# Expert weights for all partitions by DMA through DRAM, and the second scaling on GpSimd

## The chip, the cores and the metric

One core of one Trainium2 chip runs the whole kernel. The metric is the time of one execution in microseconds, read on the device; lower is better. The engines are PE (TensorE, matrix products into PSUM banks), DVE (VectorE), ACT (ScalarE), POOL (GpSimd) and SP (SyncE, which here only issues DMAs). Each works through its own instructions in order, and they meet by semaphores.

## What is computed

Two blocks on an input of 16 x 64 tokens with 128 features, all in f32. Each block is a gated cross-attention and a gated feed-forward network. The last of the four parts is the one that matters here, a mixture of 8 experts of which each token takes two:

```
scores = sigmoid(xf @ gate_w.T)                 # 1024 tokens x 8 experts
_, sel = top_k(scores + expert_bias, 2)         # two experts a token
routed = xf[tok_idx] * scores_sorted[:, None]   # the token scaled by its score
for e in range(8):
    h = silu(routed @ w1[e].T) * (routed @ w3[e].T)
    out_r = out_r + where(expert_ids == e, h @ w2[e].T, 0)
shared = silu(xf @ sw1.T) * (xf @ sw3.T) @ sw2.T
out_r  = out_r * scores_sorted[:, None]         # scaled by the score again
out    = shared.at[tok_idx].add(out_r)
```

The kernel runs every expert over all tokens, with a weight `cw[token, expert]` that is the score of the token where the expert is one of its two, and zero elsewhere. The token is multiplied by the weight ahead of the gate product (`w1`), and by the weight a second time ahead of the product with `w3`: this stands for the second scaling of the result, and zero weights drop out.

## The kernel before

The 1024 tokens are 8 tiles (`T`) of 128, taken in two halves `g` of four tiles, so 512 tokens. All tensors lie in SBUF with either tokens or features in the partitions. Work is cut into steps such as `G.0.3`. Four lists at the head of the file, one for each engine, give the order of the steps as it is executed, and a fifth gives the PSUM bank, or banks, of each PE step. Each step waits for what it needs (`need`, `wait_ge`) and announces itself (`done`). Ahead of a PE step stands a wait for the step that empties its bank (`EMPTIED`). As every engine works in order, a step that waits holds up whatever stands behind it in its list.

The steps around the change, with the lines of the profile (the matrix products share the helper at line 904, transposes the one at line 900, so the profile shows them by shape and tiles):

- `pv1.t`, `P1T.u`, `y1.t`: the end of the second attention: products with the values, transposes of the probabilities, output projection. ACT evicts them (`oT1_out`, `P1T_out`); DVE adds the residual (`x3.t`, L833) and takes statistics (`stats3.t`).
- `xT3.g`: the normalized tokens, transposed to features x tokens; `xT3_out` on ACT. `gate.g`: the router's scores. `gsig` on ACT.
- `router.g`, DVE, L841 to L858: 12 small instructions in a chain. The eighth (L852) gives `cw`; the last four cut it in three bf16 parts, `cs`, 24 columns.
- `cwT.g`, PE, L1098: four bf16 transposes of `cs`, so that the weights lie as rows; `cwT_out` (L626) copies them to SBUF as `cwT`, 24 rows x 512 tokens.
- `cwb.g.e`, PE, L1103, 8 experts x 2 halves: a bf16 product of 512 columns with a 24-row selection matrix `sel`. It adds the three parts of the row of expert e and leaves it in all 128 partitions of a PSUM bank. `sel` and the bf16 identity are made by POOL in `consts2`.
- `xs.g.e`, DVE: two instructions, `xs` = tokens x weight (L873) and `xs2` = `xs` x weight (L874), both with the weight read from PSUM. Each result has three buffers.
- `G.g.e` = `w1` times `xs`, `U.g.e` = `w3` times `xs2`, e = 0 being the shared expert without scaling. ACT: `silu` of G (L638). DVE: `hid` = silu x U (L884). `f1.g.e`: the product with `w2`, summed over e in two banks; `out.g.k` (L892) and then the output DMA of SP (L368).

The f32 product of 512 columns shows as two matmul records, that of 128 columns in `f1`, `y1` likewise as two.

Of the kernel before, what the change touches and what calls it, by code (L numbers as in the profile page):

```python
# [17 lines left out]
    kT1_out.0.1 kT1_out.0.2 kT1_out.0.5 kT1_out.0.4 kT1_out.0.0 gates kT1_out.0.3 kT1_out.0.7 kT1_out.0.6 kT1_out.1.7
    kT1_out.1.1 v1_out.3.0 lnT_out.0 v1_out.6.1 v1_out.2.1 cnT_out.0 kT1_out.1.6 sq.3 sq.2 sq.0 sq.1 lnT_out.1
    cnT_out.1 v1_out.5.1 kT1_out.1.2 sq.4 sq.5 qkT0_out.2 sq.7 qkT0_out.3 qkT0_out.1 qkT0_out.0 sq.6 v0_out.2  # L20
    qkT0_out.4 exp0.0 qkT0_out.5 exp0.1 qkT0_out.6 qkT0_out.7 v0_out.1 P0T_out.0 kT1_out.1.4 v0_out.0 P0T_out.1 exp0.2
    oT0_out.0.0 oT0_out.0.1 exp0.3 v1_out.0.0 P0T_out.2 v0_out.3 kT1_out.1.5 v1_out.1.1 kT1_out.1.3 v1_out.7.1 ln1.0
    v1_out.7.0 P0T_out.3 v1_out.0.1 v1_out.5.0 oT0_out.1.1 oT0_out.1.0 v1_out.6.0 xqT_out.0 yb.0.1 yb.0.0 ln1.1
    silu0.0.1 silu0.0.3 v1_out.4.0 silu0.0.2 silu0.0.0 v1_out.2.0 xqT_out.1 v1_out.4.1 yb.1.1 silu0.1.2 yb.1.0
    silu0.1.1 silu0.1.0 silu0.1.3 kT1_out.1.0 v1_out.1.0 v1_out.3.1 xT1_out.0 qT1_out.0.5 qT1_out.0.0 qT1_out.0.2
    qT1_out.0.6 qT1_out.0.7 qT1_out.0.1 qT1_out.0.4 qT1_out.0.3 xT1_out.1 qT1_out.1.7 qT1_out.1.2 exp1.2 qT1_out.1.4
    qT1_out.1.3 exp1.0 qT1_out.1.5 qT1_out.1.6 exp1.3 P1T_out.2 exp1.1 qT1_out.1.1 P1T_out.0 qT1_out.1.0 exp1.4 exp1.6
    P1T_out.3 exp1.7 P1T_out.1 oT1_out.1.0 oT1_out.1.1 oT1_out.0.0 P1T_out.6 oT1_out.0.1 exp1.5 P1T_out.7 exp1.11
    exp1.10 oT1_out.3.0 P1T_out.4 oT1_out.3.1 exp1.8 P1T_out.5 exp1.9 P1T_out.11 oT1_out.2.0 oT1_out.2.1 P1T_out.8
    exp1.12 P1T_out.9 P1T_out.10 exp1.13 exp1.14 oT1_out.5.0 oT1_out.5.1 oT1_out.4.0 P1T_out.12 exp1.15 oT1_out.4.1  # L30
    P1T_out.13 P1T_out.14 xT3_out.0 P1T_out.15 oT1_out.6.0 oT1_out.6.1 gsig.0 oT1_out.7.1 oT1_out.7.0 cwT_out.0
    silu.0.0 silu.0.1 silu.0.3 xT3_out.1 silu.0.4 gsig.1 silu.0.2 silu.0.6 cwT_out.1 silu.1.0 silu.0.5 silu.0.8
# [1139 lines left out]
```

## Time and profile before

| | us |
|---|---|
| time, median of 3 runs (lowest, highest) | 200.36 (200.31, 200.74) |
| the profiled execution | 200.57 |
| its span, first to last instruction | 198.8 |
| busy: PE, DVE, ACT, POOL | 190.4, 141.6, 110.5, 64.0 |

The difference of 1.8 us between the profiled execution and its span lies ahead of the first and behind the last instruction. The rows further down are those of one execution. Starts are in microseconds from the start of the span. A PE record's duration reaches to the end of the matmul's pipeline, while the next one has already begun; what a matmul costs PE is the distance from start to start.

### The profile page before, as it was taken

To read this page: it belongs to the slowest core of one execution; us is meant where nothing else is said; L and a number is where in the kernel's file an instruction comes from. 1 tells how busy PE (TensorE), PEld (TensorE's weight loads), DVE (VectorE), ACT (ScalarE), POOL (GpSimd) and SP (SyncE) were. 2 spreads that over 40 slices of the span, in tenths; PEclk is the share of its full clock that TensorE was granted. 3 is DMA by queue.
4 is the path that set the end of the run, shared out by engine and by line. 5 is a ranking of instruction groups with operands and counts; after the bars stand their busy time and mean duration, and the time that the engine had idled before them with its cause. 6 is when DMAs were issued, how large, how long until landed. Compare 5 with 4: busy or idle time off the path is not lost.

```text
span 198.8 us, 5182 instructions
## 1 busy us (share of the span) xinstructions
PE 190.4 (96%) x2112; PEld 126.0 (63%) x2112; DVE 141.6 (71%) x352; ACT 110.5 (56%) x225; POOL 64.0 (32%) x78
## 2 busy tenths in 40 slices
PE   7999999998999999899999999999999999999993
PEld 4435788763645555436578999989555654756663
DVE  1598567842658798765899999875799775669523
ACT  2577887898689555554967778754342222212110
POOL 7877696355061054050334355630200000000000
PEclk9999999999999999999999999999999999999999
DMA  5991000000040000700000000000000000010001
GB/s 176 342 335 70 3 2 0 5 3 0 0 119 3 0 0 0 241 0 5 0 3 7 5 3 3 3 3 0 3 2 0 0 3 0 0 53 0 3 0 53
DMA packets 3657, 7.20 MB, mean 36 GB/s; under 512 B 369, under 2 KB 1874, under 8 KB 3634
## 3 DMA queue, kind: packets, MB, share of 16 engines
q1 hardware_dynamic: 2912, 5.82, 8.9%
q10 hardware_dynamic: 722, 1.06, 1.6%
q8 instruction: 17, 0.28, 0.6%
q14 instruction: 6, 0.05, 0.1%
HBM read 6.35 MB, written 0.52 MB: 35 GB/s over the span
## 4 chain that ended last, share of the span: by engine, by line
PE 80%; DVE 7%; ACT 6%; POOL 3%; issue 2%; DVEq 0%
PE bank L904 68%; PE bank L900 9%; ACT layer L529 2%; PE bank L909 2%; ACT xn L548 2%; DVE xn L651 1%; POOL rs L432 1%; DVE stats L669 1%; DVE x L748 1%; ACT L577 1%; POOL xb L451 1%; DVE x L798 1%; POOL rs L435 1%; PE bank L1031 0%; DVE conv_ws L716 0%
## 5 line engine op out<-in xcount | busy, mean ns | idle before, releaser
L638 ACT ACTIVATE yz<-bank 128x512 f32<-128x512 f32 x18 | 10.6, 597 | 36.5 <-PE bank L904 36.3
L904 PE MATMUL bank<-v,wc 128*128 128x512 f32 x64 | 30.3, 595 | 0.0
L473 POOL TENSOR_TENSOR layer<-layer,rr 128x512 f32<-128x512 f32 x16 | 16.5, 1045 | 24.4 <-DVE rr L825 24.4
L904 PEld LDWEIGHTS bank<-w,yz 128*128 128x128 f32 x144 | 18.3, 191 | 7.6 <-issue 6.5
L884 DVE TENSOR_TENSOR yz<-yz,bank 128x512 f32<-128x512 f32 x18 | 12.3, 685 | 10.8 <-PE bank L904 7.0
L904 PE MATMUL bank<-w,yz 128*128 128x128 f32 x144 | 19.9, 281 | 0.0
L904 PEld LDWEIGHTS bank<-v,wc 128*128 128x128 f32 x64 | 11.2, 191 | 9.2 <-issue 8.8
L900 PE MATMUL bank<-ident,layer 128*128 128x128 f32 x104 | 15.9, 280 | 0.7 <-POOL layer L468 0.6
L904 PE MATMUL bank<-ctxT,wc 96*128 96x512 f32 x32 | 15.3, 600 | 0.6 <-issue 0.6
L904 PE MATMUL bank<-xT,w_q 128*128 128x512 f32 x32 | 15.1, 603 | 0.7 <-issue 0.7
L904 PE MATMUL bank<-wc,ctxT 96*128 96x512 f32 x32 | 15.6, 596 | 0.0
L904 PE MATMUL bank<-w_o,layer 128*128 128x128 f32 x128 | 15.6, 277 | 0.0
L904 PEld LDWEIGHTS bank<-w_o,layer 128*128 128x128 f32 x128 | 14.8, 192 | 0.1
L900 PEld LDWEIGHTS bank<-ident,layer 128*128 128x128 f32 x104 | 11.3, 141 | 3.2 <-issue 2.1
L873 DVE TENSOR_TENSOR v<-xT,bank 128x512 f32<-128x512 f32 x16 | 10.9, 682 | 3.3 <-PE bank L904 3.3
L591 ACT ACTIVATE yz<-bank 128x512 f32<-128x512 f32 x16 | 9.5, 595 | 6.1 <-PE bank L904 5.9
L503 ACT ACTIVATE kT<-bank 128x512 f32<-128x512 f32 x16 | 9.7, 604 | 5.7 <-PE bank L904 5.7
L804 DVE TENSOR_REDUCE nm<-bank 128x8 f32<-128x512 f32 x16 | 10.5, 675 | 3.3 <-PE bank L904 3.3
L614 ACT ACTIVATE layer<-bank 128x512 f32<-128x512 f32 x16 | 8.9, 595 | 4.8 <-PE bank L904 4.8
L595 ACT ACTIVATE layer<-layer 128x512 f32<-128x512 f32 x16 | 10.1, 630 | 2.4 <-DVE layer L816 2.3
L874 DVE TENSOR_TENSOR v<-v,bank 128x512 f32<-128x512 f32 x16 | 11.0, 687 | 0.6
L816 DVE TENSOR_TENSOR layer<-bank,nm 128x512 f32<-128x512 f32 x16 | 10.8, 680 | 0.8 <-PE bank L900 0.4
(157 smaller groups left out, 374.9 us busy)
## 6 DMA issues: line engine op xcount, KB each, us to landing
wc<-in_w_dram SPq DMA_DIRECT2D x2, 576.0 KB, 4.3
w<-in_w_dram SPq DMA_DIRECT2D x1, 576.0 KB, 3.6
x<-in_x_dram ACTq DMA_DIRECT2D x2, 256.0 KB, 5.4
w<-in_w_dram SPq DMA_DIRECT2D x1, 512.0 KB, 8.3
w_q<-in_wq_dram SPq DMA_DIRECT2D x1, 512.0 KB, 9.8
w_o<-in_wo_dram SPq DMA_DIRECT2D x1, 512.0 KB, 10.5
out_dram<-xq SPq DMA_DIRECT2D x4, 128.0 KB, 1.8
ctxT<-in_ctxT_dram SPq DMA_DIRECT2D x2, 192.0 KB, 6.0
```

The source lines that it names most:

```text
L473: done(pool.tensor_tensor(e, e, rr1[:, u, :].unsqueeze(2).broadcast_to([P, C1, HD]), ALU.mult), *step)
L503: done(act.activation(kT1[:, g, c, :], ps("kT1", g, c)[:, :], ACT.Copy), *step)
L591: done(act.activation(qT1[:, g, c, :], ps("qT1", g, c)[:, :], ACT.Copy), *step)
L595: done(act.activation(E1[:, u % 4, :], E1[:, u % 4, :], ACT.Exp, scale=HD**-0.5), *step)
L638: done(act.activation(sl[:, i % 3, :], ps("G", g, e)[:, :], ACT.Silu), *step)
L804: done(dve.tensor_reduce(nm1[:, u, :], grouped(ps("S1", u // 2, n=u % 2)[:, :], HD), AX.X, ALU.max, negate=True), *step)
L816: done(dve.tensor_tensor(grouped(E1[:, u % 4, :], HD), grouped(ps("S1", u // 2, n=u % 2)[:, :], HD), nm1[:, u, :].unsqueeze(2).broadcast_t ...
L873: link(dve.tensor_tensor(xs[:, i % 3, :], xT3[:, half_tokens(g)], b[:, :], ALU.mult))
L874: done(dve.tensor_tensor(xs2[:, i % 3, :], xs[:, i % 3, :], b[:, :], ALU.mult), *step)
L884: done(dve.tensor_tensor(hd[:, i % 4, :], sl[:, i % 3, :], ps("U", g, e)[:, :], ALU.mult), *step)
L900: i = pe.transpose(out[0:n_out, n * P:(n + 1) * P], src, ident[:, :])
L904: return pe.matmul(out, lhsT, rhs, start=start, stop=stop, skip_group_check=True)
```

## The change

- `cwT.g` transposes `cw` itself in f32, 8 rows; the four instructions that cut it into bf16 parts, `identb`, `sel` and their making on POOL go. `cwT` is f32, 8 rows x 1024 tokens.
- All `cwb` products go. In their place SP writes the 8 rows of a half to a DRAM tensor `cw_d`, waits until they have landed, and then issues eight DMAs, each reading one row and writing it to all 128 partitions of `cwb[:, g, e - 1, :]` (256 KB each). `cwb` takes the memory of `kT1`, the keys of the attention just finished, so there is a buffer for each of the 16.
- `xs` is one DVE instruction and waits for its DMA; both of its inputs lie in SBUF. `xs2` becomes a step of POOL, which waits for `xs`. G waits for `xs` as before, U for `xs2`.
- All lists of steps and banks are new.

The ends of the lists, where the experts stand, and the code:

```diff
 PE (from the last pv1 steps to the second half)
-    P1T.12 pv1.4 y1.5 P1T.13 P1T.14 y1.4 xT3.0 P1T.15 pv1.6 gate.0 pv1.7 y1.6 y1.7 cwT.0 U.0.0 cwb.0.1 cwb.0.5 cwb.0.3
-    cwb.0.6 cwb.0.4 G.0.0 U.0.1 G.0.1 G.0.3 U.0.3 xT3.1 cwb.0.2 f1.0.0 G.0.4 gate.1 G.0.2 U.0.4 U.0.6 U.0.2 G.1.0
-    G.0.6 f1.0.1 cwT.1 cwb.0.8 f1.0.2 G.0.5 U.0.5 cwb.1.2 f1.0.3 cwb.1.4 cwb.1.1 cwb.0.7 f1.0.4 G.0.8 U.0.8 G.0.7
+    P1T.12 pv1.4 pv1.5 xT3.0 y1.4 P1T.15 gate.0 P1T.14 U.0.0 y1.5 P1T.13 cwT.0 pv1.7 pv1.6 G.0.0 y1.7 y1.6 G.0.2 G.0.1
+    U.0.2 G.0.5 G.0.3 U.0.5 f1.0.0 G.0.4 xT3.1 U.0.1 U.0.3 gate.1 U.0.4 G.0.7 f1.0.1 G.0.6 U.0.6 G.0.8 cwT.1 f1.0.2
+    G.1.0 U.1.0 U.0.7 f1.0.3 U.0.8 f1.0.4 G.1.1 G.1.2 U.1.1 G.1.3 G.1.5 U.1.3 G.1.6 f1.0.5 f1.0.6 U.1.6 f1.0.7 f1.1.0
...
 DVE
-    router.0 x3.6 stats3.6 x3.7 stats3.7 xs.0.1 xs.0.3 xnorm.3.1 hid.0.0 hid.0.1 xs.0.4 xs.0.2 hid.0.3 xs.0.6 router.1
+    x3.5 stats3.5 xs.0.1 xs.0.2 x3.7 hid.0.0 x3.6 stats3.7 xs.0.5 stats3.6 xs.0.3 hid.0.2 xs.0.4 xs.0.8 xnorm.3.1
+    xs.0.6 hid.0.1 xs.0.7 hid.0.3 hid.0.4 router.1 hid.0.5 hid.0.6 hid.0.7 xs.1.1 xs.1.2 hid.0.8 xs.1.4 xs.1.3 xs.1.5
...
 ACT
+    P1T_out.12 P1T_out.15 gsig.0 P1T_out.14 P1T_out.13 cwT_out.0 oT1_out.7.1 oT1_out.7.0 oT1_out.6.1 oT1_out.6.0
+    silu.0.0 silu.0.2 silu.0.1 silu.0.5 silu.0.3 xT3_out.1 silu.0.4 gsig.1 silu.0.7 silu.0.6 silu.0.8 cwT_out.1
...
 POOL
+    norm1.13 xs2.0.1 xs2.0.2 xs2.0.5 rstd.3.1 xs2.0.8 xs2.0.3 xs2.0.4 xs2.0.6 xs2.0.7 xs2.1.1 xs2.1.2 xs2.1.3 xs2.1.4
+    xs2.1.6 xs2.1.5 xs2.1.7 xs2.1.8
...
+            for g in range(2):
+                for t in tiles(g):
+                    need(sp, "S1", t)
+                need(sp, "cwT_out", g)
+                sp.dma_start(cw_d[:, half_tokens(g)], cwT[:, half_tokens(g)]).then_inc(s["cw_out"], 16)
+                sp.wait_ge(s["cw_out"], 16 * (g + 1))
+                for e in range(1, EN):
+                    sp.dma_start(cwb[:, g, e - 1, :], cw_d[e - 1:e, half_tokens(g)].broadcast_to([P, HN])
+                                 ).then_inc(s[f"in_cw{g}_{e}"], 16)
             out_v = out_d.rearrange("(t p) d -> p t d", p=P)
...
+                elif name == "xs2":
+                    g, e = a
+                    i = g * E + e - 1
+                    need(pool, "xs", g, e)
+                    if i >= 3:
+                        need(pool, "U", (i - 3) // E, (i - 3) % E + 1)
+                    done(pool.tensor_tensor(xs2[:, i % 3, :], xs[:, i % 3, :], cwb[:, g, e - 1, :], ALU.mult), *step)
...
-                    link(dve.tensor_copy(cs[:, tt, 0:8], cw[:, tt, :]))
-                    link(dve.tensor_tensor(cres[:, tt, :], cw[:, tt, :], cs[:, tt, 0:8], ALU.subtract))
-                    link(dve.tensor_copy(cs[:, tt, 8:16], cres[:, tt, :]))
-                    done(dve.tensor_tensor(cs[:, tt, 16:24], cres[:, tt, :], cs[:, tt, 8:16], ALU.subtract), *step)
...
-                    dve.wait_ge(*at["cwb", g, e])
                     if i >= 3:
                         old = ((i - 3) // E, (i - 3) % E + 1)
                         need(dve, "G", *old)
-                        need(dve, "U", *old)
+                        need(dve, "xs2", *old)
...
-                    b = ps("cwb", g, e)
-                    link(dve.tensor_tensor(xs[:, i % 3, :], xT3[:, half_tokens(g)], b[:, :], ALU.mult))
-                    done(dve.tensor_tensor(xs2[:, i % 3, :], xs[:, i % 3, :], b[:, :], ALU.mult), *step)
+                    wait(dve, s[f"in_cw{g}_{e}"], 16)
+                    b = cwb[:, g, e - 1, :]
+                    done(dve.tensor_tensor(xs[:, i % 3, :], xT3[:, half_tokens(g)], b, ALU.mult), *step)
...
-                        i = pe.transpose(out[0:24, m * HD:(m + 1) * HD].bitcast(bf16), cs[:, t, :], identb[:, :])
-                elif name == "cwb":
-
-                    g, e = a
-                    pe.wait_ge(*at["cwT_out", g])
-                    i = mm(out[:, :], sel[:, e - 1, :], cwT[:, half_tokens(g)])
+                        i = pe.transpose(out[0:E, m * P:(m + 1) * P], cw[:, t, :], ident[:, :])
...
-                        need(pe, "xs", g, e)
+                        need(pe, "xs" if name == "G" else "xs2", g, e)
```

## Rows read from the trace of the kernel before

**Rows 1.** Stretches: length; busy PE, PEld, DVE, ACT, POOL; clock; DMA share, GB/s.

```profile
0.00:140.00 140.00, 134.60 (x1857) 92.75 (x1858) 101.84 (x278) 96.58 (x202) 62.70 (x76) 1.00 0.15 47
140.00:195.60 55.60, 55.60 (x257) 33.16 (x255) 38.91 (x73) 13.90 (x23) 1.26 (x2) 1.00 0.02 6
```

**Rows 2.** The chain that ended last, in order of time: start, us, what.

```profile
157.53 37.88 PE bank L904 x180
```

**Rows 3.** Timeline of PE from 133 us: start, us, tiles, shape, count.

```profile
132.98 0.60 PE L900 MATMUL bank<-ident,layer 128*128 128x128 f32 x4
133.51 1.16 PE L904 MATMUL bank<-layer,v 64*64 64x64 f32 x64
134.60 1.06 PE L904 MATMUL bank<-w,xT 128*128 128x8 f32 x8
...
136.68 3.84 PE L904 MATMUL bank<-w_o,layer 128*128 128x128 f32 x32
140.45 0.39 PE L1098 MATMUL bank<-identb,cs 128*24 128x128 bf16 x4
140.77 1.13 PE L904 MATMUL bank<-xT,wc 128*128 128x512 f32 x2
141.83 1.25 PE L904 MATMUL bank<-cwT,sel 24*128 24x512 bf16 x5
143.01 1.12 PE L904 MATMUL bank<-xT,wc 128*128 128x512 f32 x2
143.97 3.60 PE L904 MATMUL bank<-v,wc 128*128 128x512 f32 x8
147.40 0.60 PE L900 MATMUL bank<-ident,xn 128*128 128x128 f32 x4
```

**Rows 4.** Timeline of PE from 157 us, around other products of the weights.

```profile
157.78 1.16 PE L904 MATMUL bank<-w,yz 128*128 128x128 f32 x8
158.77 1.88 PE L904 MATMUL bank<-v,wc 128*128 128x512 f32 x4
...
161.99 0.82 PE L904 MATMUL bank<-cwT,sel 24*128 24x512 bf16 x3
162.74 0.49 PE L904 MATMUL bank<-w,yz 128*128 128x128 f32 x2
```

**Rows 5.** Timelines of ACT and DVE around the router of the first half.

```profile
135.94 0.18 DVE L841 TENSOR_SCALAR sc<-ez 128x32 f32<-128x32 f32 x1 [2.32 <-ACT ez L622]
...
138.55 0.19 DVE L852 SCALAR_TENSOR_TENSOR cw<-rank,sc 128x32 f32<-128x32 f32 x1
...
140.88 0.59 ACT L626 ACTIVATE cwT<-bank 24x512 bf16<-24x512 bf16 x1 [2.98 <-PE bank L1098]
```

**Rows 6.** Costliest groups: out<-in, count, busy us, mean ns, idle before.

```profile
L473 POOL TENSOR_TENSOR layer<-layer,rr 128x512 f32<-128x512 f32 x16 | 16.5, 1045 | 24.4 <-DVE rr L825 24.4
...
L873 DVE TENSOR_TENSOR v<-xT,bank 128x512 f32<-128x512 f32 x16 | 10.9, 682 | 3.3 <-PE bank L904 3.3
...
L451 POOL TENSOR_TENSOR xb<-x,rows 128x512 f32<-128x512 f32 x4 | 5.0, 1275 | 8.8 <-DVE x L798 8.8
```

**Rows 7.** DMA issues: count, KB each, median us from issue to landing.

```profile
wc<-in_w_dram SPq DMA_DIRECT2D x2, 576.0 KB, 4.3
w<-in_w_dram SPq DMA_DIRECT2D x1, 576.0 KB, 3.6
...
out_dram<-xq SPq DMA_DIRECT2D x4, 128.0 KB, 1.8
ctxT<-in_ctxT_dram SPq DMA_DIRECT2D x2, 192.0 KB, 6.0
```

**Rows 8.** Timelines of DVE and POOL: one step beside a POOL step, and alone.

```profile
130.62 1.80 DVE L651 TENSOR_SCALAR xn<-x,mv,rs 128x128 f32<-128x128 f32 x4
...
130.79 1.05 POOL L473 TENSOR_TENSOR layer<-layer,rr 128x512 f32<-128x512 f32 x1 [0.78 <-DVE rr L825]
...
144.90 1.11 DVE L651 TENSOR_SCALAR xn<-x,mv,rs 128x128 f32<-128x128 f32 x4
```

More of the change, by code:

```diff
@@ L16 @@
+    f1.1.8 f1b.1
 """
 ACT = """
[L18 to L32, printed above, removed]
@@ L44 @@
[L44 to L47 removed]
+    stats.0.0 stats.0.1 cnorm.0 wabs xnorm.0.0 gq cnorm.1 xnorm.0.1 mask ssr.1 ssr.0 ssr.2 ssr.3 ssr.6 nqk.0 nqk.1
@@ L48 @@
+    xs.1.6 hid.1.0 hid.1.1 out.0.0 out.0.1 hid.1.3 hid.1.2 xs.1.8 xs.1.7 hid.1.4 hid.1.6 hid.1.5 hid.1.7 hid.1.8
+    out.1.0 out.1.1
 """
 POOL = """
-    consts0 consts2 rstd.0.0 biases rstd.0.1 consts1 xb.0.1 xb.0.0 rq.1 rq.0 rq.2 rq.3 norm0.0 norm0.1 wtap norm0.2
-    rstd.1.0 norm0.3 rstd.1.1 tap.0.1 tap.0.0 tap.1.1 tap.1.0 xb.1.0 rstd.2.0 xb.1.1 rstd.2.1 norm1.2 norm1.0 norm1.3
-    norm1.1 norm1.6 norm1.7 norm1.4 norm1.5 norm1.11 norm1.8 norm1.9 norm1.10 norm1.12 norm1.13 norm1.14 rstd.3.0
@@ L97 @@
            "qT1": "qT1_out", "S1": "sub1", "P1T": "P1T_out", "pv1": "oT1_out", "y1": "x3", "xT3": "xT3_out",
-           "gate": "gsig", "cwT": "cwT_out", "cwb": "xs", "G": "silu", "U": "hid", "f1": "out"}
+           "gate": "gsig", "cwT": "cwT_out", "G": "silu", "U": "hid", "f1": "out"}
 def results(step):
@@ L159, in build_program @@
         ident = sb("ident", [P, P])
-        identb = sb("identb", [P, P], bf16)
         onesf = sb("onesf", [P, P])
@@ L164, in build_program @@
         before = sb("before", [P, E, E])
-        sel = sb("sel", [24, E, P], bf16)
         idle = sb("idle", [P, 256], bf16)
@@ L205, in build_program @@
         cw = sb("cw", [P, T, E])
-        cres = sb("cres", [P, T, E])
-        cs = sb("cs", [P, T, 24], bf16)
-        cwT = sb("cwT", [24, T * P], bf16)
+        cwT = sb("cwT", [E, T * P])
+        cw_d = nc.dram_tensor("cw_rows_dram", [E, T * P], f32).ap()
         xn = sb("xn", [P, T, D])
@@ L250, in build_program @@
         sl = moe_b[:, 0:1536].rearrange("p (i n) -> p i n", i=3)
+        cwb = kT1
         hd = moe_b[:, 1536:3584].rearrange("p (i n) -> p i n", i=4)
@@ L391, in _ @@
                 elif name == "consts2":
-                    link(pool.memset(identb[:, :], 0.0))
-                    link(pool.affine_select(out=identb[:, :], in_=identb[:, :], compare_op=ALU.not_equal, fill=1.0,
-                                            base=0, pattern=[[-1, P]], channel_multiplier=1))
                     link(pool.memset(before[:, :, :], 1.0))
-                    link(pool.affine_select(out=before[:, :, :], in_=before[:, :, :], compare_op=ALU.is_gt,
-                                            fill=0.0, base=0, pattern=[[1, E], [-1, E]], channel_multiplier=0))
-                    i = pool.memset(sel[:, :, :], 0.0)
-                    for n in range(3):
-                        link(i)
-                        i = pool.affine_select(out=sel[:, :, :], in_=sel[:, :, :], compare_op=ALU.not_equal,
-                                               fill=1.0, base=-E * n, pattern=[[-1, E], [0, P]],
-                                               channel_multiplier=1)
-                    done(i, *step)
+                    done(pool.affine_select(out=before[:, :, :], in_=before[:, :, :], compare_op=ALU.is_gt,
+                                            fill=0.0, base=0, pattern=[[1, E], [-1, E]], channel_multiplier=0), *step)
                 elif name == "biases":
@@ L625, in _ @@
                     act.wait_ge(*at["cwT", a[0]])
-                    done(act.activation(cwT[:, half_tokens(a[0])], ps("cwT", a[0])[0:24, 0:256].bitcast(bf16),
-                                        ACT.Copy), *step)
+                    done(act.activation(cwT[:, half_tokens(a[0])], ps("cwT", a[0])[0:E, :], ACT.Copy), *step)
                 elif name == "silu":
```

66 lines of the change are left out of this document (38 added, 28 removed), and 9 rows, old and new, of the table PE_BANKS.

## The prediction

> **What bounds the kernel now.** I looked first at the stretches of the span. From 140 to 195.6 us PE is busy for the whole 55.6 us, while DVE is at 38.9, ACT at 13.9, POOL at 1.3 and the DMA engines at 2% [rows 1]. A busy PE need not be a PE that paces itself, as its records reach over each other, so I looked next at the chain that ended last: its final piece before the tail is 37.88 us of PE alone, without a step of another engine in it [rows 2]. So in this stretch each microsecond taken off PE's list is a microsecond of the kernel, and what is taken off DVE is worth nothing by itself. Ahead of 140 us PE lacks 5.4 us of being full (140.0 - 134.6) [rows 1]; that is where the order of the work could still gain or lose. The clock is at full speed in both stretches (1.00), the 2.4 GHz level, and nothing in the change makes PE idle for long, so I leave it out of the sum.
>
> The timeline of PE gives the prices, read from start to start. Eight records of G and U take 3.43 us (143.97 to 147.40), so one f32 product of 512 columns, two records, takes 0.86 us. A `pv1` takes 1.09 (133.51 to 134.60), two `y1` 3.77 (136.68 to 140.45) [rows 3], an `f1` of eight records 0.99 (157.78 to 158.77) [rows 4].
>
> **The change, part by part.**
>
> *The products `cwb`.* Sixteen go, all behind 140 us. Five in a row take 1.18 us (141.83 to 143.01) [rows 3], three 0.75 (161.99 to 162.74) [rows 4]; the record's own length is longer and is not the price. They stand in eight runs (5, 3, 2, 2 and four single ones), so 0.25 each with the step into and out of a run: 16 x 0.25 = 4.0 us off PE. Their banks come free too; PE was not waiting for banks here, so that counts nothing.
>
> *The transposes `cwT`.* Four bf16 ones take 0.32 us (140.45 to 140.77), four f32 ones 0.53 (132.98 to 133.51) [rows 3]. Twice 0.2: +0.4 us. The copy `cwT_out` is 0.59 us as before [rows 5], 512 columns again.
>
> *The router* loses four of twelve chained DVE instructions: from the start of its first to that of L852 it is 2.6 us [rows 5], and the rest is gone. PE has `P1T.14`, `U.0.0`, `y1.5` and `P1T.13` between `gate.0` and `cwT.0`: 0.53 + 0.86 + 1.9 + 0.53 = 3.8 us, which covers 2.6 + 0.2 and the way over ACT. Nothing. The removed making of `sel` and `identb` on POOL lies in the first microseconds, where PE waits for loads: nothing.
>
> *The way through DRAM, first half.* This is the new wait. I count from the end of `cwT.0` on PE. ACT has `P1T_out.13` in front of the copy; the copy started 0.43 behind the start of the transposes when nothing stood in front (140.88) [rows 3, 5], now about 0.75, so it ends 1.35 behind their start, 0.8 behind their end. Then the write of 16 KB: the outputs, 128 KB to DRAM, take 1.8 from issue to landing [rows 7]. Below that is something less for the size: I take 1.5, bounds 1.2 and 1.8. Then the read of a row into 128 partitions, 256 KB: between the 1.8 of 128 KB and the 3.6 of 576 KB [rows 7]; on the line between them it is 2.3, and 1.8 and 3.6 are the bounds. With 0.1 for each of two semaphores: 0.8 + 0.1 + 1.5 + 0.1 + 2.3 = 4.8 for the first row. The line gives 1.0 for each further 256 KB, so the second is there at 5.8, `xs.0.2` (0.68, L873, taken the same with both inputs in SBUF) [rows 6] ends at 6.55. PE meanwhile has `pv1.7`, `pv1.6`, `G.0.0`, `y1.7`, `y1.6`: 1.09 + 1.09 + 0.86 + 3.77 = 6.8, and only then `G.0.2`. Covered, by 0.2 us. If the read is at its upper bound, PE waits 1.1.
>
> *POOL's product.* `xs2` reads two tensors and writes a third, like L451, 1.27 us; the one in place, L473, takes 1.05 [rows 6]. DVE took 0.69, so U gets its input 0.6 later behind `xs` than before. `xs2.0.1` and `xs2.0.2` follow `xs.0.1` (done 5.5): 5.6 + 1.3 + 1.3 = 8.2, while PE reaches `U.0.2` at 6.8 + 1.7 = 8.5. Covered by 0.3. Later an expert costs PE 0.86 + 0.86 + 0.99 = 2.7 us, POOL 1.3 and DVE 0.68 + 0.69 = 1.4, so neither becomes the bound, with three buffers to run ahead.
>
> *What is queued behind the new waits.* Behind `xs.0.1` on DVE stand `xs.0.2`, `x3.7`, `hid.0.0`, `x3.6` and, through the statistics, the second half's `xT3.1`. From the start of `G.0.2` PE has seven products of 0.86 and one `f1`, 7.0 us, to `xT3.1`; `rstd.3.1` stands behind `xs2.0.5` on POOL, which needs `U.0.2` (2.6 behind that start) and takes 1.3; with 1.1 for `xnorm.3.1` [rows 8] 2.0 us are left for `rstd`. Covered. On SP the output DMAs stand behind the second half's rows, but `out.0.0` comes behind `f1.0.8`, long after them.
>
> *Second half.* `cwT.1` to the first row again 4.8, `xs.1.1` done at 5.5. PE has three `f1` and four G or U: 3.0 + 3.4 = 6.4. Covered by 0.8, and by the same reckoning not covered with a read at the upper bound (0.5 short).
>
> Since the covers are 0.2, 0.3 and 0.8 us wide and the bounds reach over them, I put 0.3 us of waits on each half: +0.6 (0 to 2.2).
>
> *The new orders* of all that lies ahead of 140 us: no row prices them. PE lacks 5.4 us there; part of it is the start, where it waits for loads. I take nothing, and 1.5 us either way as bounds.
>
> **The sum**, on the profiled execution: 200.57 - 4.0 + 0.4 + 0.6 = 197.6 us. Of its 200.57, 198.8 are the span and 1.8 lie around it, which stay. It stood 0.2 above the median of 200.36, so the median to expect is 197.4.
>
> **The rivals.**
>
> *The two multiplications get in each other's way.* For: `xnorm` of four instructions takes 1.11 us alone and 1.80 when a POOL product of 1.05 runs beside it [rows 8]; so DVE can be made to wait for POOL for a good part of such an instruction. Against: that is a tensor_scalar, and no row has a tensor_tensor with both inputs in SBUF beside POOL. Before, `xs` had one input in PSUM; now both lie in SBUF, and `xs2` runs beside the next `xs`. If they exclude each other, an `xs` that comes second starts up to 1.27 us late, an `xs2` up to 0.68. In the middle of a half the three buffers absorb it (0.68 + 1.27 = 1.95 against PE's 2.7 an expert). At the opening, where PE's list has G and U without `f1` between, it does not: `xs.0.2` behind `xs2.0.1`, then `xs.0.3` behind `xs2.0.5`, then `xs.1.2` behind `xs2.1.1`. Three times about 0.7 net of the covers: +2.1, so 199.5 us; the ends are +0.7 and four times 1.27 less 0.8, +4.3.
> The Trainium skill, page "SBUF — State Buffer", section "Who interferes with whom", states just this: a DVE instruction with two SBUF inputs contends with a GpSimd instruction that reads SBUF, since its second input comes through the shared read interface, and the second to start blocks until the first ends. Of this rule the trace shows only the tensor_scalar case, and it agrees there; by the rule this rival and not the forecast would come true.
>
> *The way through DRAM is slower than the cover: the kernel becomes slower than before.* Write and first read are 3.9 us in my sum. The two halves give up their covers of 0.2 and 0.8 and then pay in full; the gain of 3.0 is gone when the way is 2.3 us longer, at 6.2. For: a load of 192 KB landed after 6.0 us when others were in flight [rows 7]; eight rows of one half are in flight together, and all 128 reads of each go to the same 2 KB. Against: the DMA engines are at 2% here [rows 1], and the first row has nobody in front. With 6.0 for the read: +3.7 in each half less the covers, 6.4, of which 0.6 is counted: 203.2 us.
>
> *The new orders lose ahead of 140 us.* If PE lacks twice as much there, 5.4 more: 202.8 us. Or they gain: with 1.5 to 2 us of it recovered, 195.6 us.
>
> **How the numbers follow.** Forecast (small waits) 0.45; orders gain besides, 195.6, 0.08; the two products exclude each other, 199.5, 0.31; slow way, 203.2, 0.10; orders lose, 202.8, 0.06. A difference of 0.2% (0.4 us) is about what a measurement of this kernel can tell. The first two are faster throughout. Of the third 0.24 is faster, 0.04 within 0.4 us and 0.03 slower, for its ends are 198.1 and 201.7. Of the last two 0.01 is faster, 0.02 the same, 0.13 slower. So faster 0.78, same 0.06, slower 0.16. The range runs from 195.8, the lower part of the case with better orders, to 200.9, over most of the third case, and leaves out the last two.
>
> **What would show it.** No `cwb` records and a PE full from `G.0.2` on; a shorter stretch from `cwT.0` to the end by some 3 us. The wait of PE ahead of `G.0.2` and `G.1.1`, and whether a DMA or `xs` ended it, tells the way through DRAM; the landing times stand with the DMA issues. The duration of `xs` beside `xs2`, 0.68 or up to 1.9 us, and of `xs2`, 1.27 or more, tell the second rival; waits of PE for POOL at U too. The gaps of PE ahead of 140 us tell the orders. I am wrong if a broadcast row needs more than 3.6 us, or if the waits at the openings sum to more than 2.2 us.

## The result: slower, 203.8 us where 197.4 was forecast

The changed kernel takes 203.81 us in the median (203.08 to 206.05) where the kernel before took 200.55 on the same chip: ratio 1.0174, interval 1.0089 to 1.0259. The profiled execution took 203.08 us, with a span of 201.3. The sign was wrong, and the time lies outside the range of 195.8 to 200.9. The whole interval lies above 1, so the kernel is slower; that it is so by 2 per cent is not shown. Ratios come from the undisturbed executions alone and medians from all of them, so the two can differ by some tenths of a per cent; the differences in microseconds further down are worked out from the ratios.

The stretches of the changed kernel, with the columns of [rows 1]:

```profile
0.00:140.00 140.00, 132.72 (x1846) 91.53 (x1847) 100.75 (x272) 97.00 (x204) 57.02 (x70) 1.00 0.15 48
140.00:195.60 55.60, 49.79 (x236) 30.62 (x235) 32.41 (x53) 12.60 (x22) 22.92 (x18) 1.00 0.29 79
```

PE was full behind 140 us. Now it lacks 5.81 us there (55.60 - 49.79), and DVE and POOL both have less to do than PE. This is the whole term of the waits, forecast at 0.6. With it the sum is 200.57 - 4.0 + 0.4 + 5.8 = 202.8, near the 203.08 of the profiled execution. Ahead of 140 us PE lacks 7.3 us where it lacked 5.4; what the new orders are worth in all is measured below.

Five of PE's eight waits, from its timeline (start, us, product, and in brackets how long PE had been idle and what ended it); the other three are 0.22 us at 142.95, 0.66 at 158.10 and 0.68 at 177.36, and the eight sum to the 5.81:

```profile
145.30 2.25 PE L904 MATMUL bank<-v,wc 128*128 128x512 f32 x4 [0.37 <-POOL v L470]
148.53 1.96 PE L904 MATMUL bank<-v,wc 128*128 128x512 f32 x4 [0.98 <-DVE v L874]
...
153.34 0.63 PE L900 MATMUL bank<-ident,xn 128*128 128x128 f32 x4 [1.11 <-DVE xn L657]
...
169.72 2.86 PE L904 MATMUL bank<-v,wc 128*128 128x512 f32 x6 [0.51 <-DVE v L874]
173.86 2.82 PE L904 MATMUL bank<-v,wc 128*128 128x512 f32 x6 [1.28 <-DVE v L874]
```

L874 is now `xs`, L470 `xs2`, L657 `xnorm`. In the timeline of [rows 3] and [rows 4] no such bracket stands. All of the eight but one name DVE, so the chain of waits has to say what DVE waited for (start, us, what):

```profile
136.17 0.58 ACT cwT L633
136.82 1.47 DMA cw_rows_dram<-cwT
138.31 0.33 SPq L373
...
140.10 5.45 DMA kT<-cw_rows_dram
...
145.67 0.69 DVE v L874
...
146.70 1.69 DVE v L874
```

Two things stand in these lines. The fifth row, issued at 140.10, is there at 145.55, and `xs.0.5` starts at once: a wait for a row. Right behind it an `xs` takes 1.69 us, the next one 0.69. The timelines of DVE and then of POOL say why:

```profile
146.70 1.68 DVE L874 TENSOR_TENSOR v<-xT,kT 128x512 f32<-128x512 f32 x1
...
150.11 3.09 DVE L657 TENSOR_SCALAR xn<-x,mv,rs 128x128 f32<-128x128 f32 x4
153.21 0.69 DVE L874 TENSOR_TENSOR v<-xT,kT 128x512 f32<-128x512 f32 x1
154.87 0.69 DVE L884 TENSOR_TENSOR yz<-yz,bank 128x512 f32<-128x512 f32 x1 [0.97 <-PE bank L904]
```

```profile
146.57 1.26 POOL L470 TENSOR_TENSOR v<-v,kT 128x512 f32<-128x512 f32 x1 [1.33 <-PE bank L904]
...
150.63 2.48 POOL L470 TENSOR_TENSOR v<-v,kT 128x512 f32<-128x512 f32 x2 [1.04 <-PE bank L904]
154.92 2.49 POOL L470 TENSOR_TENSOR v<-v,kT 128x512 f32<-128x512 f32 x2 [1.80 <-PE bank L904]
```

An `xs` that meets an `xs2` takes 1.68 us instead of 0.69, and `xnorm.3.1`, which took 1.11 alone [rows 8], takes 3.09 beside two of them. The `hid` at 154.87 (L884), one input of which is in PSUM, takes its 0.69 beside POOL as ever. The groups of the page and its table of DMA issues put it together (out<-in, count | busy us, mean ns; then KB each, median us to landing):

```profile
L470 POOL TENSOR_TENSOR v<-v,kT 128x512 f32<-128x512 f32 x16 | 21.3, 1344 | 35.5 <-DVE v L874 24.0
...
L874 DVE TENSOR_TENSOR v<-xT,kT 128x512 f32<-128x512 f32 x16 | 14.4, 928 | 10.6 <-DMA kT<-cw_rows_dram 8.0
...
kT<-cw_rows_dram SPq DMA_DIRECT2D x16, 256.0 KB, 5.2
```

`xs` has a mean of 928 ns where the multiplication with one input in PSUM had 682 [rows 6]. So two causes were on the table, rows that come late and two engines that exclude each other, and a third, the new orders.

### The profile page after: what moved, and what is told of

Read it like the earlier page. It is cut to its first block, busy times and chain, and to the rows that moved or that the text cites. A ratio compares the mean times of both kernels' runs of the same rounds, so it can differ in the third digit from the quotient of the medians.

```text
span 201.3 us, 5162 instructions
## 1 busy us (share of the span) xinstructions
PE 185.2 (92%) x2096; PEld 124.1 (62%) x2096; DVE 135.2 (67%) x328; ACT 109.6 (54%) x225; POOL 79.9 (40%) x88
## 4 chain that ended last, share of the span: by engine, by line
PE 54%; DVE 16%; DMA 11%; POOL 5%; ACT 5%; issue 5%; SPq 2%; DVEq 0%
PE bank L904 45%; PE bank L900 8%; DMA kT<-cw_rows_dram 5%; DMA w<-in_w_dram 4%; DVE v L874 4%; DVE xn L657 3%; ACT layer L536 3%; DVE yz L692 1%; DMA cw_rows_dram<-cwT 1%; SPq L373 1%; POOL xb L451 1%; DVE yz L794 1%; POOL yz L462 1%; POOL rs L435 1%; ACT xn L555 1%
## 5 line engine op out<-in xcount | busy, mean ns | idle before, releaser
L904 PE MATMUL bank<-v,wc 128*128 128x512 f32 x64 | 31.9, 608 | 4.7 <-DVE v L874 4.3
L470 POOL TENSOR_TENSOR v<-v,kT 128x512 f32<-128x512 f32 x16 | 21.3, 1344 | 35.5 <-DVE v L874 24.0
L874 DVE TENSOR_TENSOR v<-xT,kT 128x512 f32<-128x512 f32 x16 | 14.4, 928 | 10.6 <-DMA kT<-cw_rows_dram 8.0
L884 DVE TENSOR_TENSOR yz<-yz,bank 128x512 f32<-128x512 f32 x18 | 12.0, 682 | 13.2 <-PE bank L904 8.1
L904 PEld LDWEIGHTS bank<-v,wc 128*128 128x128 f32 x64 | 10.3, 189 | 16.2 <-issue 11.7
L904 PE MATMUL bank<-w,yz 128*128 128x128 f32 x144 | 18.3, 276 | 0.0
L904 PE MATMUL bank<-wc,ctxT 96*128 96x512 f32 x32 | 16.3, 596 | 0.0
L900 PE MATMUL bank<-ident,layer 128*128 128x128 f32 x104 | 15.4, 277 | 0.1
L900 PEld LDWEIGHTS bank<-ident,layer 128*128 128x128 f32 x104 | 11.9, 143 | 3.6 <-issue 1.1
L904 PE MATMUL bank<-kT,yz 64*64 64x64 f32 x512 | 9.5, 220 | 2.8 <-issue 2.8
L904 PEld LDWEIGHTS bank<-kT,yz 64*64 64x64 f32 x512 | 8.4, 135 | 4.9 <-issue 3.4
```

What stands on the lines that cost most here:

```text
L470: done(pool.tensor_tensor(xs2[:, i % 3, :], xs[:, i % 3, :], cwb[:, g, e - 1, :], ALU.mult), *step)
L874: done(dve.tensor_tensor(xs[:, i % 3, :], xT3[:, half_tokens(g)], b, ALU.mult), *step)
L884: done(dve.tensor_tensor(hd[:, i % 4, :], sl[:, i % 3, :], ps("U", g, e)[:, :], ALU.mult), *step)
L900: i = pe.transpose(out[0:n_out, n * P:(n + 1) * P], src, ident[:, :])
L904: return pe.matmul(out, lhsT, rhs, start=start, stop=stop, skip_group_check=True)
```

## The experiments

Four parts can be taken apart: the products on PE that go, the new orders, the way through DRAM, POOL's multiplication. All ratios are to the kernel before on the same chip.

**POOL's multiplication.** The step `xs2` goes back from POOL's list into DVE's, at 16 places:

```diff
-    norm1.13 xs2.0.1 xs2.0.2 xs2.0.5 rstd.3.1 ...
+    norm1.13 rstd.3.1
...
+                elif name == "xs2":
+                    ...
+                    done(dve.tensor_tensor(xs2[:, i % 3, :], xs[:, i % 3, :], cwb[:, g, e - 1, :], ALU.mult), *step)
```

> The changed kernel with one part undone: the second multiplication is back on DVE (its own steps in DVE's list, weights still from SBUF by DMA through DRAM). Theory P (the DVE product with two SBUF inputs and the POOL product exclude each other): no product of DVE takes more than 0.70 us, xnorm.3.1 is back at 1.1 us, the waits of PE behind xs, xs2 and xnorm that are not a DMA's (some 3 us in the profile) go, and the time is 200.3 to 201.3 us against 203.8 of the changed kernel. Theory D (the way through DRAM is what costs): the rows land as late as before, and the time stays within 1 us of 203.8. Theory O (the orders ahead of the experts cost it): also about 203.8.

Measured: 201.70 us, ratio 1.0017 (0.9982 to 1.0051), 1.6 per cent below the changed kernel, and not told apart from the kernel before. Groups, mean ns in the last number before the second bar:

```profile
L881 DVE TENSOR_TENSOR v<-v,kT 128x512 f32<-128x512 f32 x16 | 11.0, 686 | 1.1 <-PE bank L911 1.0
L874 DVE TENSOR_TENSOR v<-xT,kT 128x512 f32<-128x512 f32 x16 | 10.7, 687 | 7.8 <-DMA kT<-cw_rows_dram 7.4
```

DVE has 32 multiplications of 0.69 where it had 16 of 0.93, and the kernel is faster. What DVE still waits for is rows. PE still waits 0.89 us where the fifth row is needed, at 149.49.

**Rows that don't have to be waited for.** A load of other data (rows of `w0`) stands in for the weights: the 16 rows come right behind the steps S1, and nothing is written to DRAM. Everything else is as in the changed kernel; the weights are other numbers.

```diff
-                need(sp, "cwT_out", g)
-                sp.dma_start(cw_d[:, half_tokens(g)], cwT[:, half_tokens(g)]).then_inc(s["cw_out"], 16)
-                sp.wait_ge(s["cw_out"], 16 * (g + 1))
                 for e in range(1, EN):
-                    sp.dma_start(cwb[:, g, e - 1, :], cw_d[e - 1:e, half_tokens(g)].broadcast_to([P, HN])
+                    sp.dma_start(cwb[:, g, e - 1, :], w0_d[8 * g + e:8 * g + e + 1, 28:540].broadcast_to([P, HN])
```

> The changed kernel without the wait for the weights: the 16 row DMAs read rows of a weight tensor from DRAM and are issued when the keys are no longer needed, long ahead of the experts; the write to DRAM is left out. So the experts are scaled by wrong weights; all else is as it was. Theory D: the openings of both halves run full, and the time falls by 3 to 4 us, to about 200.2. Theory P: only the DMA part of the waits goes (0.4 at G.0.2, 0.7 at G.1.1, and what row 5 was late, about 1), products of 1.3 to 1.7 us on DVE stay, and the time is 201.5 to 202.3. Theory O: 203 or more.

Measured: 205.22 us, ratio 1.0239 (1.0183 to 1.0296): no faster than the changed kernel, above the numbers of the theories of the rows and of POOL, and in the range of the third, the orders. The intervals of the two overlap, so that it is slower is not shown. The waits for rows are gone from PE's timeline; those that POOL makes are not:

```profile
156.60 0.63 PE L897 MATMUL bank<-ident,xn 128*128 128x128 f32 x4 [2.25 <-DVE xn L654]
...
176.37 2.82 PE L901 MATMUL bank<-v,wc 128*128 128x512 f32 x6 [1.27 <-DVE v L871]
```

So the 1.28 at 173.86 of the changed kernel, which stands there behind a row, comes without rows as well: there both causes fall on one wait. The same with both multiplications on DVE:

> Both of the above: rows that are there early (of a weight tensor, so wrong weights) and the second multiplication on DVE. If P and D together are all that costs the changed kernel its gain, PE is full from the first expert on and the time is 197.5 to 198.5. Theory O: the lists ahead of the experts cost something by themselves, and the time stays above 199.5.

Measured: 202.38 us, ratio 1.0052 (1.0022 to 1.0082): 3.8 us less by DVE's doing it, but still above the 197.5 to 198.5 expected of a kernel without these waits. By the number this is the theory of the orders; the next runs show that it is not the orders alone. And with the lists of the kernel before as well (its orders, less the steps `cwb`; an `xs2` behind each `xs` on DVE):

> The orders of the kernel before, with the 16 products taken out of PE's list and nothing else moved: rows from a weight tensor are loaded early (so wrong weights), both multiplications on DVE, four f32 transposes for four bf16. This prices the products alone. By the sum of the prediction: 200.55 - 4.0 + 0.4 = 197.0 us (196.7 to 197.6). If the products were covered by something else, for instance by DVE's pace, less: 198.5 or more. Against the run with the new orders and the same mechanism it says what the new orders are worth: theory O wants a difference of 2 us or more.

Measured: 200.69 us, ratio 0.9996 (0.9974 to 1.0018), with the products gone and no wait for a row. The expected 3.6 us were eaten somewhere, and little of it is where the rows are used: behind 140 us PE has two waits there, 0.34 and 0.57 us. The stretch in which they are loaded, with the columns of [rows 1], of this kernel:

```profile
100.00:120.00 20.00, 17.40 (x508) 15.13 (x506) 15.03 (x32) 11.97 (x22) 7.22 (x7) 0.91 0.38 109
```

and of the kernel before:

```profile
100.00:120.00 20.00, 19.95 (x592) 17.35 (x594) 18.74 (x41) 14.48 (x26) 8.58 (x9) 1.00 0.02 5
```

PE lacks 2.6 us in it, and the granted clock is 0.91, which means that part of the stretch went at the lower level of 1.2 GHz. The chain of this kernel has one piece there:

```profile
107.20 2.60 issue
```

PE stands in the middle of a run of 64x64 products (49 of 128 were done) and waits for no other engine. The loads began at 103.23 us. If they make this gap, they cost most of what they were meant to save. The next runs load a single 256 KB row at 56 us, 47 us earlier, and every expert uses it; so both the place and the size of the load (256 KB for 4 MB) change:

```diff
+            sp.dma_start(row1[:, :], w0_d[1:2, 28:540].broadcast_to([P, HN])).then_inc(s["in_cw0_1"], 16)
             sp.dma_start(w2[:, :, :], w2_d.rearrange("p (e d) -> p e d", d=D)).then_inc(s["in_w2"], 16)
...
-                    wait(dve, s[f"in_cw{g}_{e}"], 16)
+                    wait(dve, s["in_cw0_1"], 16)
```

**The products alone: old orders, one row, both multiplications on DVE.**

> As the run with the old orders and early rows, but a single stand-in row of 256 KB, loaded at about 50 us, serves all 16 products of each kind (so wrong weights); the 4 MB of row loads are gone. Theory F (fetch): in the runs with early rows PE stood still for 2.8 to 4 us in the middle of a run of 64 x 64 products near 106 us, with nothing to wait for, while the row loads filled the DMA engines, because its own instructions come by DMA and were queued behind them; afterwards its clock fell for a few microseconds. Without these loads that gap is under 0.5 us, the clock stays at 1.00, and the time is 196.7 to 197.5: the products are worth their 4.0 us less 0.4. Rival: the products were never worth it (their place in the list was covered), and the time stays above 199.

Measured: 197.62 us, ratio 0.9808 (0.9735 to 0.9881), 3.9 us below the kernel before (200.6 x 0.0192; 2.4 to 5.3 by the interval). The gap of 2.60 is down to 0.36: in 100 to 120 us PE is busy for 19.64 us. So the loads at that place were the cause of most of it, and the sixteen products less the dearer transposes are worth 3.6 within the interval, as the sum said.

**With the new orders.**

> The new orders with the same stand-in row for all (wrong weights) and the second multiplication on DVE: no way through DRAM, no product on POOL. What it takes more than the old orders with the same mechanism is the price of the new orders alone. Theory F also for the orders: they put S1 and pv1, the steps of 64 x 64 products, closer together, so PE uses up its instructions faster than they are fetched; gaps of about 1 us each stay near 105, 111 and 119 us, in which PE waits for nothing, and the time is 2.5 to 4 us above the old orders. Rival: those gaps were chance or came with the row loads, and the two are within 1 us.

Measured: 198.40 us, ratio 0.9837 (0.9761 to 0.9913): the new orders take some 0.6 us net, less than the intervals can tell from nothing, and not the 2.5 to 4 expected. They do have the flaw that was expected, which the chain shows in this kernel,

```profile
104.92 1.27 issue
...
118.23 1.34 issue
```

and in the changed one:

```profile
105.65 1.02 issue
...
111.37 0.62 issue
...
118.98 1.21 issue
```

Each is inside the products of one S1. The chain of the kernel before has no such piece there. Part of it may be won back elsewhere: over the first 90 us PE is busy for 86.3 us in the kernel with one row and the new orders, and for 85.0 in the kernel before.

**With the new orders and POOL's multiplication.** One edit further, `xs2` on POOL, still without any wait for rows:

> The same with the second multiplication on POOL, as in the changed kernel, and no way through DRAM. Theory P: DVE products of 1.3 to 1.7 us beside POOL, xnorm.3.1 of 3 us, and 2 to 3.5 us more than with DVE alone. If the two engines do not hinder each other, the same or slightly faster, since DVE is relieved.

Measured: 202.28 us, ratio 1.0044 (0.9998 to 1.0091). POOL's multiplication alone costs 4.2 us here (0.0207 x 200.6), more than the products gave. PE's three waits behind 140 us, at 153.05, 173.67 and 177.17, are 2.25, 1.28 and 0.67 us, 4.2 in sum; the run with one row and DVE alone has five small ones, 0.45 at most and 1.6 in sum. Its `xnorm.3.1`, with POOL's `xs2` from 149.84 for 2.48 us beside it:

```profile
149.89 3.01 DVE L649 TENSOR_SCALAR xn<-x,mv,rs 128x128 f32<-128x128 f32 x4 [0.93 <-POOL rs L427]
```

**The way through DRAM alone: old orders, both multiplications on DVE.** Write and reads are as in the changed kernel.

> The real way through DRAM and right weights in the old orders, both multiplications on DVE. PE has only U.0.0 and G.0.0 (1.7 us) between cwT.0 and the first product that needs a row, so it waits about 4 us there, and then for one row each 1.05 us. Theory D prices the way at 1.5 us for the write and 3.1 to the first row: 197.2 + 4.5 + 1 = about 202.5 us. If it lands under 200.5, the way is cheaper than I read it from the changed kernel.

Measured: 203.99 us, ratio 1.0114 (1.0038 to 1.019), 6.1 us above the run with one row, and 1.5 above the expected 202.5. The chain, and then PE's timeline, where the old orders leave two products, 1.7 us, to cover the way:

```profile
140.87 0.59 ACT cwT L632
...
141.54 1.45 DMA cw_rows_dram<-cwT
143.01 3.16 DMA kT<-cw_rows_dram
```

```profile
147.86 4.44 PE L910 MATMUL bank<-v,wc 128*128 128x512 f32 x5 [5.31 <-DVE v L880]
```

The way itself is 1.45 + 3.16 = 4.6 us, and PE is idle for 5.31. The five records behind it take 4.44 us, where four took 1.88 at full clock [rows 4]; the granted clock of 140 to 150 us is 0.76 in this kernel. So this idle PE pays twice, once for the wait and once for the lower clock behind it, and the second part was not in the expected sum.

**More cover.** The sum of the parts says that a version with the DRAM way, both multiplications on DVE and enough work in front of the first rows should beat both kernels. DVE's list is changed to match (`xnorm.3.1` ahead of `xs.0.4`, `xs.1.4` later), and the rows are read in the order in which DVE takes them.

```diff
-    ... pv1.7 pv1.6 G.0.0 y1.7 y1.6 G.0.2 G.0.1 U.0.2 G.0.5 G.0.3 U.0.5 f1.0.0 ...
+    ... pv1.7 pv1.6 G.0.0 y1.7 y1.6 f1.0.0 G.0.1 G.0.2 U.0.2 G.0.5 G.0.3 U.0.5 ...
...
-    ... U.0.8 f1.0.4 G.1.1 G.1.2 U.1.1 G.1.3 G.1.5 U.1.3 G.1.6 f1.0.5 f1.0.6 U.1.6 f1.0.7 f1.1.0 f1.0.8 ...
+    ... U.0.8 f1.0.4 f1.0.5 f1.0.6 f1.0.7 f1.0.8 G.1.1 G.1.2 U.1.1 G.1.3 G.1.5 U.1.3 G.1.6 U.1.6 f1.1.0 ...
...
-                for e in range(1, EN):
+                for e in ((1, 2, 5, 3, 4, 8, 6, 7), (1, 2, 3, 5, 6, 4, 8, 7))[g]:
```

> The changed kernel with both multiplications on DVE and more of PE's own work put between the transposes of the weights and the first products that need a row: f1.0.0 and G.0.1 stand ahead of G.0.2, and f1.0.5 to f1.0.8 ahead of G.1.1 (about 1.0 us and 4.0 us more cover). The rows are read in the order in which DVE takes them. Everything is computed. If the waits at the openings are only missing cover, the gaps of PE at 145 to 148 us (0.38 and 1.05) and 170 to 176 us (0.83, 0.40, 1.08, 0.40) of the run with both multiplications on DVE go to under 1 us in sum, and the time falls from 201.4 to 198.5 (197.8 to 199.5), below both kernels. Rival: the rows come too slowly for any order, 1.05 us each while DVE needs 1.37 an expert besides its hid steps, so the waits move to later G and U products and the time stays above 200.5.

Measured: 202.22 us, ratio 1.0024 (0.9989 to 1.006). This is in the range of the rival (above 200.5), but not for its reason. The waits for rows are gone, and three others have come, all made by my lists, as PE's timeline shows:

```profile
145.89 1.13 PE L911 MATMUL bank<-w,yz 128*128 128x128 f32 x8 [0.76 <-issue]
...
153.65 1.10 PE L911 MATMUL bank<-v,wc 128*128 128x512 f32 x2 [1.28 <-DVE v L874]
...
185.28 1.95 PE L911 MATMUL bank<-v,wc 128*128 128x512 f32 x4 [1.73 <-DVE v L881]
```

By the lists, `f1.0.0` stands right behind `y1.6`, whose bank it takes (the profile names no engine for this wait, and the next run, with the order changed, is without it); `G.0.4` waits for an `xs` that DVE has behind `xnorm.3.1`; and `U.1.4` for `xs2.1.4`, which DVE has behind the outputs of the first half, and those wait for `f1b.0`. The mended lists (the two outputs go forward on DVE as well):

```diff
-    ... y1.6 f1.0.0 G.0.1 G.0.2 ... G.0.4 xT3.1 U.0.1 ... f1.0.8 G.1.1 ... f1.1.1 f1b.0 U.1.2 ...
+    ... y1.6 G.0.1 f1.0.0 G.0.2 ... G.0.4 U.0.1 xT3.1 ... f1.0.8 f1b.0 G.1.1 ... f1.1.1 U.1.2 ...
```

> The run with more cover, mended where its profile showed PE waiting for the new lists and not for rows: G.0.1 ahead of f1.0.0 (gap of 0.93 us at 144.9), U.0.1 ahead of xT3.1 (1.45 at 151.8), and f1b.0 with its two outputs before the second half's products instead of ahead of U.1.2 (1.90 at 183.0). Everything is computed, both multiplications on DVE. If those gaps were only places in the lists, 3 to 4 us go: 198.5 in the median from 202.2. The gaps of PE at 105.5, 111.2 and 118.8 (1.22, 0.82, 1.99) that wait for nothing, and the lower clock behind the last, stay. Rival: DVE has three multiplications of 0.69 us an expert where two were, 2.1 us against PE's 2.7, and any list only moves the wait: above 200.

Measured: 198.05 us (197.56 to 198.53), ratio 0.9856 (0.983 to 0.9882): 2.9 us under the 200.92 of the kernel before on this chip, and the fastest version that computes everything. Two of the three waits are gone, 2.5 us of the 3.4 that the ratios of the two runs differ by. The one of 1.28 is still there, as the swap of `U.0.1` and `xT3.1` doesn't touch it. PE's timeline shows it, and the second opening running through:

```profile
151.66 1.96 PE L911 MATMUL bank<-v,wc 128*128 128x512 f32 x4 [1.28 <-DVE v L874]
...
166.66 4.63 PE L911 MATMUL bank<-w,yz 128*128 128x128 f32 x40
171.12 7.37 PE L911 MATMUL bank<-v,wc 128*128 128x512 f32 x16
```

The third run tries the same tail behind the old orders:

```diff
+    ... (the list before, to) y1.4 xT3.0 P1T.15 gate.0 U.0.0 pv1.6 pv1.7 cwT.0 G.0.0 y1.6 y1.7 f1.0.0 G.0.1 G.0.2 ...
```

> The same tail, but the lists of the kernel before up to xT3.0, then P1T.15, gate.0, U.0.0, pv1.6, pv1.7, cwT.0, G.0.0, y1.6, y1.7, f1.0.0, G.0.1: so the stretch of 64x64 products has its old order. By the theory that the old order keeps PE's instructions coming, the gaps at 105 to 119 us (about 3 us, and the clock that fell behind them) are gone; the cover ahead of G.0.1 is some 1.4 us shorter, so PE waits 0.5 to 1.5 us there. Sum: 200.6 - 3.6 (products) + 1 = 198, range 197 to 199.5, below both kernels, and with less spread than the runs with the new orders. Rival: the old order costs elsewhere what it gains there, and it equals the other run of this call within 0.5 us.

Measured: 198.94 us, ratio 0.9921 (0.989 to 0.9952). The gaps at 105 to 119 us are away, and PE waits instead at `y1` (0.77, for an output of `pv1` on ACT) and at G.0.1 (0.44). It ends 0.9 us behind the other (1.3 by the ratios); the old orders are no gain here.

**Does cover also heal POOL's multiplication?** The fastest version with `xs2` back on POOL, nothing else changed:

> The fastest run so far (more cover, mended, 198.05 us) with one edit: the second multiplication is POOL's again, everything else in the same order. Everything is computed. If the cost of POOL's multiplications was only that their openings had no cover, it costs nothing here: 198.0 to 198.6. If DVE and POOL exclude each other at SBUF, xs and xnorm.3.1 take up to 1.3 us longer each, and the steps behind them come late at both openings: 2 to 4 us more, 200 to 202, as between the runs with one row (198.4 and 202.3).

Measured: 202.19 us, ratio 1.0036 (0.9997 to 1.0074), 3.6 us more (0.018 x 200.9). PE's timeline in the place of the one wait above:

```profile
152.74 1.95 PE L904 MATMUL bank<-v,wc 128*128 128x512 f32 x4 [2.03 <-DVE v L874]
...
155.90 1.10 PE L904 MATMUL bank<-v,wc 128*128 128x512 f32 x2 [0.78 <-POOL v L470]
...
159.57 1.10 PE L904 MATMUL bank<-v,wc 128*128 128x512 f32 x2 [0.82 <-DVE v L874]
```

and in DVE's timeline `xnorm.3.1` now meets no `xs2`, but starts later than the 149.80 of the version without POOL:

```profile
150.88 1.11 DVE L657 TENSOR_SCALAR xn<-x,mv,rs 128x128 f32<-128x128 f32 x4 [1.97 <-POOL rs L435]
```

It has its 1.11 us back, and waits 1.97 for `rstd.3.1`, which stands behind `xs2.0.5` on POOL. So POOL costs in two ways: DVE's instructions take longer beside its own, and it is a queue in front of the statistics.

## Why the prediction was wrong, step by step

*What bounds the kernel* was read rightly: PE alone behind 140 us, and every microsecond off its list counts. The run with one row and the old orders gave 3.9 us for it (2.4 to 5.3) where the sum had 4.0 - 0.4 = 3.6.

*The transposes* took 0.53 in the first half as counted (135.47 to 136.00 on PE) and 0.44 in the second (162.50 to 162.94), and *the router* held nobody up at the first half.

*The way through DRAM.* The copy ended 0.74 behind the transposes (0.8 forecast), the write took 1.47 (1.5), further rows came at the forecast 1.0 each: 138.31 + 3.1, the shortest landing, is 141.4 for the first, and the fifth was there at 145.55, so 1.04 each. The first read was under-priced, 3.1 for 2.3, inside its bound of 3.6, and in the second half it took some 3.5 (issued at 165.32, and `xs.1.1` starts at 168.88); that is more than the waits at `G.0.2` and `G.1.1`, 0.22 and 0.51. What failed is that the step priced the first two rows only. The list takes expert 5 third, and its row is read fifth: by the forecast's own numbers it is there at 4.8 + 4 x 1.0 = 8.8 and `xs.0.5` is done at 9.5, where PE asks at 6.8 + 2.6 = 9.4. There was no cover at all, and with the measured 3.1 it is 0.9 short. The run with both multiplications on DVE waits just that at `G.0.5`: 0.89. In the changed kernel PE had already lost 0.59 at `G.0.2` and `U.0.2`, and the wait moves one product on: the row of 145.55, `xs.0.5`, the long `xs.0.3` behind it, and 0.98 at `G.0.3`, 148.53. The second half has the same fault: `xs.1.4`, whose row is read fourth, stands ahead of the `xs.1.3` that PE needs third.
The Trainium skill, page "SBUF — State Buffer", section 'The DMA setup-cost knee (why "@ 1 MiB" ≠ asymptote)', fits a transfer as about 2 us and its bytes over 436 GB/s. By that, as an estimate, the 256 KB row would take 2.6 us and the 16 KB write 2.0; the measured 3.1 and 1.47 decide, and the fit is off by 0.5 and 0.6, once to either side.

*POOL's multiplication* is the step that failed worst, twice over. Its chance of excluding DVE's was put at 0.31, and it came true: 1.68 for 0.69 us, mean 928 ns over all sixteen. And the rival's price of 2.1 us was too small: four pairs of runs that differ by nothing else have 3.1, 3.8, 4.2 and 3.6 us (1.0174 and 1.0017, 1.0239 and 1.0052, 1.0044 and 0.9837, 1.0036 and 0.9856), within the ends of 0.7 to 4.3 that it was given. The pricing looked at `xs` against `xs2` only. It left out `xnorm.3.1`, though [rows 8] had just this instruction at 1.80 instead of 1.11 beside one POOL product; the step on what is queued behind the waits put it in at 1.1, with 2.0 us of room. It took 3.09, and PE waited 1.11 for it, and 2.25 in the two runs with POOL's product whose rows were there early. The queue itself was counted rightly: `rstd.3.1`, behind `xs2.0.5` on POOL, took 1.8 (147.80 to 149.59) of the 2.0 left for it; only in the last run, with more cover, did it hold up `xnorm.3.1`. The first two `xs2` took 2.91 for 2.6 and began on a late row, so `U.0.2`, covered by 0.3 in the forecast, waited 0.37. And in the middle of a half, where three buffers were to absorb the exclusion, they did not: PE waits 0.66 at `G.0.7` and 0.68 at `G.1.6`, and the run with one row has its 0.67 there too.
The Trainium skill, page "SBUF — State Buffer", section "Who interferes with whom", had the mechanism. The trace now agrees in both directions: two inputs in SBUF, 1.68 us beside POOL; one in PSUM, 0.69 beside POOL. I held it at 0.31 for want of a row with that form; a rule that names the very form, and one row of a neighbouring form that agrees, should have made it the likeliest case.

*The new orders* at 0 with 1.5 either way: 0.6 net, right in size.

*The rivals* were priced one at a time, as if one came true and the others not. Two came: late rows and exclusion. Rows cost 3.6 us on DVE (1.0017 against 0.9837), POOL 4.2 without waits for rows; the changed kernel is 7.3 us above the old orders with one row (1.0174 against 0.9808), where these two and the 0.6 of the orders sum to 8.4, so they overlap by 1.1 (less than the intervals, of 0.7 to 1.7 us either way each, can show; but the 1.28 at `G.1.3`, which POOL makes without rows, and rows make as 0.92 without POOL, is such a place; with neither it is 0.45). Either one alone takes up the 3.6 that the products give. The point named for "I am wrong", waits of over 2.2 us at the openings, is what came: 1.6 at the first (0.22, 0.37, 0.98) and 1.8 at the second (0.51, 1.28), of the 5.8 in all.

## What to carry to other kernels

Before a multiplication goes to GpSimd to relieve VectorE, look at what VectorE will run beside it: each instruction with two SBUF inputs, and the `tensor_scalar` of a normalization too, then can wait until GpSimd's instruction of 1.27 us ends (here 1.0 us, and 2.0 beside two of them). If VectorE isn't the bound (38.9 of 55.6 us), leave it there. A broadcast that PE makes in 0.25 us can be had from DRAM for nothing only if the list covers write, first read, and then each row in the order of use: here 0.7 + 1.5 + 3.1 + 0.7 = 6 us (copy, write, read, `xs`) and then 1.04 a row, at every place where a batch of rows begins; sum the cover to the fifth row, not to the first. Add the rivals that can come true together.
